# Layer 2 of a graph kernel: the gates' products spread over the adjacency groups, activations moved with them, statistics instructions for the norm

### Which function is being tuned?

```python
def _layernorm(x, eps=1e-05):
    m = jnp.mean(x, axis=-1, keepdims=True)
    v = jnp.var(x, axis=-1, keepdims=True)
    return (x - m) / jnp.sqrt(v + eps)

def _gru_cell(x, h, W_ih, W_hh, b_ih, b_hh):
    gi = x @ W_ih.T + b_ih
    gh = h @ W_hh.T + b_hh
    i_r, i_z, i_n = jnp.split(gi, 3, axis=-1)
    h_r, h_z, h_n = jnp.split(gh, 3, axis=-1)
    r = jax.nn.sigmoid(i_r + h_r)
    z = jax.nn.sigmoid(i_z + h_z)
    n = jnp.tanh(i_n + r * h_n)
    return (1.0 - z) * n + z * h

def _L2_gnn_ref(states, adj, ...):
    agg = adj @ states
    msg = jax.nn.relu(agg @ W_msg.T + b_msg)
    return _gru_cell(msg, states, W_ih, W_hh, b_ih, b_hh)

h = jnp.maximum(_layernorm(x), 0.0)      # ahead of layer 2
x = x + _L2_gnn_ref(h, adj, ...)
h = jnp.maximum(_layernorm(x), 0.0)      # ahead of layer 3
```

### What was edited?

In `late_layers` TensorE's six gate products, which followed group 2 in a row, follow one group each: groups 0, 2, 3, 4, 5 and 6 (the message product stays at group 1), and the transposes of the new state follow group 9 instead of 7. The sigmoid of r moves from g = 2 to 4, that of z from 3 to 6, the tanh from 4 to 7; VectorE's parts from 3, 5 and 8 to 5, 7 and 10. The norm is made with `bn_stats` and `bn_aggr` on VectorE, four each a block, in place of a reduction, a scaling, and four squares on ScalarE; its root moves from g = 10 to 11 and its scaling from 10 to 12, which is the strip's last iteration. GpSimd subtracts the mean where it added the negated mean, and starts on the variance's semaphore. The norm ahead of layer 2 is changed in the same way. Layer 0 keeps the old norm.

```diff
@@ -952,6 +952,75 @@
 
+def block_stats(step, dve, passed, x, parts, mv, stat, blocks):
+
+    for b in range(blocks):
+        last = dve.bn_stats(parts[:, b, :], x[:, b, :])
+    step(last)
+    dve.sem_inc(passed, 1)
+    for b in range(blocks):
+        last = dve.bn_aggr(mv[:, b, :], parts[:, b, :])
+    step(last)
+    return dve.tensor_scalar(stat[:, 0, :], mv[:, :, 1], EPS, None, ALU.add)
+
+
+def block_root(act, stat, var_ready, std_ready, turn):
+    act.wait_ge(var_ready, turn)
+    act.activation(stat[:, 1, :], stat[:, 0, :], ACT.Sqrt).then_inc(std_ready, 1)
+
+
+def inverse_std(step, dve, stat, std_ready, turn):
+    var, std, inv, total = (stat[:, k, :] for k in range(4))
+    dve.wait_ge(std_ready, turn)
+    step(dve.reciprocal(inv, std))
+    step(dve.scalar_tensor_tensor(total, inv, -0.5, var, ALU.mult, ALU.mult))
+    step(dve.tensor_tensor(total, total, inv, ALU.mult))
+    step(dve.scalar_tensor_tensor(inv, total, 1.5, inv, ALU.add, ALU.mult))
+
+
+STATS_STEPS = 2 + 4
+
+
+class FirstStats:
...
+    def begin(self, dve, step, g):
+        dve.wait_ge(self.x_loaded[g], 16)
+        if g >= 2:
+            dve.wait_ge(self.centred_ready, g - 1)
+        block_stats(step, dve, self.passed, self.x_of(g), self.parts, self.mv[:, g % 2], self.stat[:, g % 2], CB)\
+            .then_inc(self.var_ready, 1)
+
+    def centre(self, pool, g):
+        pool.wait_ge(self.var_ready, g + 1)
+        if g >= 2:
+            pool.wait_ge(self.h_ready, g - 1)
+        pool.tensor_tensor(self.centred[:, g % 2], self.x_of(g), over(self.mv[:, g % 2, :, 0], CB), ALU.subtract)\
+            .then_inc(self.centred_ready, 1)
+
+    def root(self, act, g):
+        block_root(act, self.stat[:, g % 2], self.var_ready, self.std_ready, g + 1)
+
+    def finish(self, dve, step, g):
+        inverse_std(step, dve, self.stat[:, g % 2], self.std_ready, g + 1)
+        dve.wait_ge(self.centred_ready, g + 1)
+        dve.scalar_tensor_tensor(self.h_of(g), self.centred[:, g % 2], 0.0, over(self.stat[:, g % 2, 2, :], CB), ALU.max, ALU.mult)\
+            .then_inc(self.h_ready, 1)
+
+
 def late_layers(nc, t, m, dram):
 
...
@@ -1005,7 +1073,7 @@
         W_MSG, W_I, W_H = 0, 1, 4
         w = lambda k: m.w_gru[:, k, :]
         as_nodes = lambda v: v.rearrange("p (b d) -> p b d", b=CB)
-        STEPS2 = 3 + NORM_STEPS
+        STEPS2 = 4 + STATS_STEPS
         STEPS3 = 2
 
         def streams(engine, body):
@@ -1070,16 +1138,29 @@
                     last = pe.transpose(to[:, b * P:(b + 1) * P], blocks[b], m.ident[:])
                 last.then_inc(ready, 1)
 
-            def gates(e):
+            def behind2(g, e):
                 h_e = h_t[:, bass.ts(e, CW)]
-
-                pe.matmul(hn_acc[:], w(W_H + 2), h_e, start=True, stop=True)
-                pe.matmul(r_acc[:], w(W_H), h_e, start=True, stop=False)
-                pe.matmul(z_acc[:], w(W_H + 1), h_e, start=True, stop=False)
-                pe.wait_ge(msg_ready, e + 1)
-                pe.matmul(r_acc[:], w(W_I), msg[:], start=False, stop=True).then_inc(r_acc_ready, 1)
-                pe.matmul(in_acc[:], w(W_I + 2), msg[:], start=True, stop=True).then_inc(n_acc_ready, 1)
-                pe.matmul(z_acc[:], w(W_I + 1), msg[:], start=False, stop=True).then_inc(z_acc_ready, 1)
+                if g == 0:
+                    if isinstance(e, int) and e == 0:
+                        pe.wait_ge(h2_out, NG)
+                    pe.matmul(hn_acc[:], w(W_H + 2), h_e, start=True, stop=True)
+                elif g == 1:
+                    pe.wait_ge(acc_out, e + 1)
+                    pe.matmul(side[:], w(W_MSG), agg[:, 0, :], start=True, stop=True).then_inc(msg_acc_ready, 1)
+                elif g == 2:
+                    pe.matmul(r_acc[:], w(W_H), h_e, start=True, stop=False)
+                elif g == 3:
+                    pe.matmul(z_acc[:], w(W_H + 1), h_e, start=True, stop=False)
+                elif g == 4:
+                    pe.wait_ge(msg_ready, e + 1)
+                    pe.matmul(r_acc[:], w(W_I), msg[:], start=False, stop=True).then_inc(r_acc_ready, 1)
+                elif g == 5:
+                    pe.matmul(in_acc[:], w(W_I + 2), msg[:], start=True, stop=True).then_inc(n_acc_ready, 1)
+                elif g == 6:
+                    pe.matmul(z_acc[:], w(W_I + 1), msg[:], start=False, stop=True).then_inc(z_acc_ready, 1)
+                elif g == 9:
+                    pe.wait_ge(gru_ready, e + 1)
+                    turn(node, [new[:, b * P:(b + 1) * P] for b in range(CB)], gru_turned)
 
             def project_sides(s, e3):
 
@@ -1108,16 +1189,7 @@
                     if s is not None:
                         group(s, k, g, h3 if layer3 else h2)
                     if e is not None:
-                        if g == 1:
-                            if isinstance(e, int) and e == 0:
-                                pe.wait_ge(h2_out, NG)
-                            pe.wait_ge(acc_out, e + 1)
-                            pe.matmul(side[:], w(W_MSG), agg[:, 0, :], start=True, stop=True).then_inc(msg_acc_ready, 1)
-                        elif g == 2:
-                            gates(e)
-                        elif g == 7:
-                            pe.wait_ge(gru_ready, e + 1)
-                            turn(node, [new[:, b * P:(b + 1) * P] for b in range(CB)], gru_turned)
+                        behind2(g, e)
                     if e3 is not None and g == 2:
                         project_sides(s, e3)
 
@@ -1140,19 +1212,17 @@
                 if g == 1:
                     act.wait_ge(msg_acc_ready, e + 1)
                     act.activation(msg[:], side[:], ACT.Relu, bias=m.b_msg[:]).then_inc(msg_ready, 1)
-                elif g == 2:
+                elif g == 4:
                     act.wait_ge(r_acc_ready, e + 1)
                     act.activation(r[:], r_acc[:], ACT.Sigmoid, bias=m.b_rz[:, 0:1]).then_inc(r_ready, 1)
-                elif g == 3:
+                elif g == 6:
                     act.wait_ge(z_acc_ready, e + 1)
                     act.activation(z[:], z_acc[:], ACT.Sigmoid, bias=m.b_rz[:, 1:2]).then_inc(z_ready, 1)
-                elif g == 4:
+                elif g == 7:
                     act.wait_ge(n_sum_ready, e + 1)
                     act.activation(n_in[:], n_in[:], ACT.Tanh, bias=m.b_ih[:, 2:3]).then_inc(n_ready, 1)
-                elif g == 9:
-                    norm_squares(act, x3, unused, stat, CB, mean_ready, squares_ready, e + 1)
-                elif g == 10:
-                    norm_root(act, stat, var_ready, std_ready, e + 1)
+                elif g == 11:
+                    block_root(act, stat, var_ready, std_ready, e + 1)
                 elif g == 12:
                     act.wait_ge(h3_ready, e + 1)
                     act.sem_inc(m.passed, 1)
@@ -1164,13 +1234,10 @@
                     act.activation(agg[:, 1, :], acc[1][:], ACT.Copy).then_inc(acc_out, 1)
                     return
                 if isinstance(s, int) and s == 0:
-                    first.squares(act, 0)
                     first.root(act, 0)
                     upper(s, 0)
                     upper(s, 1)
                     for g in range(NG):
-                        if g < NG - 1:
-                            first.squares(act, g + 1)
                         act.wait_ge(first.h_ready, g + 1)
                         act.activation(h2[0][:, g * CB:(g + 1) * CB, :], h2_group[:, g % 2], ACT.Copy).then_inc(h2_high_ready, 1)
                         if g < NG - 1:
@@ -1199,31 +1266,31 @@
                     .then_inc(low_ready, 1)
 
             def behind2(g, e, step):
-                if g == 3:
+                if g == 5:
                     dve.wait_ge(r_ready, e + 1)
 
                     step(dve.scalar_tensor_tensor(n_in[:], hn_acc[:], m.b_hh[:, 2:3], r[:], ALU.add, ALU.mult))
                     dve.wait_ge(n_acc_ready, e + 1)
                     dve.tensor_tensor(n_in[:], n_in[:], in_acc[:], ALU.add).then_inc(n_sum_ready, 1)
-                elif g == 5:
+                elif g == 7:
                     dve.wait_ge(n_ready, e + 1)
 
                     step(dve.tensor_tensor(diff[:], h_t[:, bass.ts(e, CW)], n_in[:], ALU.subtract))
                     dve.wait_ge(z_ready, e + 1)
                     step(dve.tensor_tensor(diff[:], diff[:], z[:], ALU.mult))
                     dve.tensor_tensor(new[:], n_in[:], diff[:], ALU.add).then_inc(gru_ready, 1)
-                elif g == 8:
+                elif g == 10:
                     x_e = x[:, bass.ts(e, CB), :]
                     if not (isinstance(e, int) and e == 0):
                         dve.wait_ge(x3_kept, e)
                     dve.wait_ge(gru_turned, e + 1)
                     step(dve.tensor_tensor(x3[:], x_e, as_nodes(node[:]), ALU.add))
-                    norm_mean(step, dve, x3[:], stat, mean_ready)
-                elif g == 9:
-                    norm_variance(dve, stat, squares_ready, var_ready, e + 1)
```

(39 more changed lines are left out.)

### What did one profiled run look like?

One profiled execution on the slowest core, in us unless ns is written; L12 is line 12 of the kernel. 1 busy time (PEld: TensorE's weight loads), 2 busy tenths in 40 slices (PEclk: granted clock), 3 DMA queues, 4 the chain that ended last, 5 costly groups with the idle time before them and its releaser, 6 DMA issues. The chain is left out here.

```text
span 2358.9 us, 60433 instructions
## 1 busy us (share of the span) xinstructions
PE 2157.7 (91%) x19383; PEld 1721.5 (73%) x19383; DVE 1799.2 (76%) x4419; ACT 1676.2 (71%) x3117; POOL 518.4 (22%) x182
## 2 busy tenths in 40 slices
PE   7988866999999999999999999999588988999998
PEld 7887854777777777777777777777456666888887
DVE  6445445887887778788887878788687777888887
ACT  5323224887887788788888888788677776777775
POOL 1000002433343333333333434330221111000000
PEclk9998977999999999999999999999899999999999
DMA  9878755444443444344444444442577777999997
GB/s 302 284 246 274 263 160 176 119 120 112 114 124 107 117 114 121 104 117 121 117 117 111 123 108 114 121 117 65 181 224 251 250 258 247 355 366 355 371 367 268
DMA packets 357706, 447.08 MB, mean 190 GB/s; under 512 B 19664, under 2 KB 201936, under 8 KB 357584
## 3 DMA queue, kind: packets, MB, share of 16 engines
q1 hardware_dynamic: 336768, 423.69, 57.2%
q10 hardware_dynamic: 20816, 22.16, 3.4%
HBM read 361.89 MB, written 83.89 MB: 189 GB/s over the span
## 5 line engine op out<-in xcount | busy, mean ns | idle before, releaser
L815 DVE CUSTOM_DVE_ANT_0 at_probs<-at_scores,at_mask 128x512 f32<-128x512 f32 x1024 | 703.9, 688 | 233.6 <-PE at_scores L660 178.8
L758 ACT ACTIVATE at_probs<-at_probs,at_neg 128x1024 f32<-128x1024 f32 x512 | 597.2, 1166 | 177.8 <-DVE at_neg L826 177.8
L645 POOL TENSOR_SCALAR at_mask<-at_a_in 128x1024 bf16<-128x1024 f32 x124 | 450.1, 3630 | 1117.0 <-DMA at_a_in<-adj_in 668.6
L660 PE MATMUL at_scores<-k_stack_sb,at_q_in 128*128 128x512 f32 x1024 | 508.2, 498 | 47.9 <-DVE at_top L815 47.7
L1198 DVE TENSOR_TENSOR ll_a_low<-ll_a_in,ll_a_high 128x1024 fp32r<-128x1024 f32 x384 | 471.9, 1267 | 92.5 <-ACT ll_a_high L1133 78.6
L697 PE MATMUL at_turned<-ident,at_probs 128*128 128x128 f32 x4096 | 537.2, 275 | 0.1
L697 PEld LDWEIGHTS at_turned<-ident,at_probs 128*128 128x128 f32 x4096 | 478.3, 141 | 28.5 <-issue 1.7
L1133 ACT ACTIVATE ll_a_high<-ll_a_in 128x1024 fp32r<-128x1024 f32 x384 | 396.0, 1055 | 91.2 <-PE ll_acc L1065 91.0
L783 ACT ACTIVATE at_probs<-at_turned 128x512 f32<-128x512 f32 x768 | 434.1, 604 | 28.1 <-PE at_turned L697 24.7
L1063 PE MATMUL ll_acc<-ll_a_high,ll_h_high 128*128 128x512 f32 x768 | 316.5, 412 | 39.0 <-DVE ll_a_low L1198 22.9
L672 PE MATMUL at_value<-at_probs,v 128*32 128x128 f32 x8192 | 333.4, 281 | 0.0
(11 more groups left out here) (173 smaller groups left out, 1707.8 us busy)
## 6 DMA issues: line engine op xcount, KB each, us to landing
ll_a_in<-adj_t SPq DMA_DIRECT2D x256, 512.0 KB, 5.0
l_a_in<-adj_in SPq DMA_DIRECT2D x64, 1024.0 KB, 8.3
at_a_in<-adj_in SPq DMA_DIRECT2D x128, 512.0 KB, 5.1
adj_t<-at_stage SPq DMA_DIRECT2D x128, 512.0 KB, 3.8
ll_a_in<-adj_in SPq DMA_DIRECT2D x128, 512.0 KB, 6.8
k_stack_sb<-k_parts ACTq DMA_DIRECT2D x32, 256.0 KB, 4.5
at_q_in<-q_parts SPq DMA_DIRECT2D x256, 32.0 KB, 4.0
l_x<-x_in SPq DMA_DIRECT2D x8, 256.0 KB, 8.9
```

The costliest lines, as they stand in the source:

```text
L645: pool.tensor_scalar(mask[:, k, c * SW:(c + 1) * SW], a_in[:, c * SW:(c + 1) * SW], 0.0, HIDE, ALU.is_equal, ALU.mult).then_inc(mask_ready, 1)
L660: pe.matmul(scores[p % 2][:], q_in[:, h, :], m.k_stack[:, h, p * CW:(p + 1) * CW], start=True, stop=True).then_inc(scores_ready, 1)
L758: act.activation(probs[:, h, c * SW:(c + 1) * SW], probs[:, h, c * SW:(c + 1) * SW], ACT.Exp, bias=neg[:, 1, h:h + 1], accum_out=sums[:, h ...
L815: dve.tensor_tensor_reduce(out=probs[:, h, part], in0=scores[p % 2][:], in1=mask[:, k, part], scale=1.0, scalar=LOWEST, op0=ALU.add, op1=A ...
```

### How fast was the old version?

| what | value |
|---|---|
| time, median of 3 runs | 2362.27 us (2360.6 to 2362.33) |
| the profiled execution: its time, its span | 2360.67 us, 2358.9 us |
| busy: PE, DVE, ACT, POOL | 2157.7, 1799.2, 1676.2, 518.4 us |
| high part of a group, ACT L1133, mean from 1590 to 2000 us | 1049 ns |
| low part of a group, DVE L1198, in a typical strip | 1.23 us |
| reduction, scalings of the norm, DVE L73, L74, L87, in a typical strip | 0.69, 0.17, 0.36 us |
| a square of the norm and the read of its sum, ACT L81 | 0.39, 0.19 us (4 each a block) |
| the norm's root, ACT L92, and its table load | 0.21, 1.28 us |
| scale of the norm, DVE L103; copy of the normed state, ACT L1159 | 0.69, 0.63 us |
| r, z, ACT L1145, L1148; the tanh, ACT L1151 | 0.69, 0.69, 0.73 us |
| low part of the normed state, POOL L1288 | 2.32 us |

### What was predicted before the run?

The prediction took ScalarE and VectorE, each running in order, as limits beside PE. Seven strips +3.5 us, the opening +2.5 and the strip behind the last chunk +2.5 made +8.5: 2371 us, range 2354 to 2382.

### Faster or slower?

Slower: a run takes 1.5% more time than it did.

The changed kernel takes 2397.34 us (median of 4 runs, 2396.84 to 2398.76) against 2362.3 us: slower by 35 us, a ratio of 1.0151 with a 95% interval of 1.0133 to 1.0168.

The account below looks back on a forecast made before the run.

Parts of the forecast that it names:

- The chain of a strip: In a strip, from z's product through norm and copy to the next split: 18.0 us plus some 0.3 of latencies.
- The product of z: In a strip, behind seven groups of about 1.4 us and seven products of 0.86: 15.6 us into the strip.
- Seven strips: Each strip was to take 33.9 us, 0.5 more than before; +3.5 us for the seven.
- The opening: Where VectorE is busy 51.42 of 55.00 us: +0.3 us for each of eight blocks, +2.5 us.
- The end: Strip behind the last chunk: PE's group 14 waits for the state's last low half, two iterations later; +2.5 us.
- The gates' spread: In a strip, removes six 0.86 us products in a row that stop ScalarE and VectorE; saving lost to the late norm.

### Why was the prediction wrong?

It forecast 2371 us, slower by 8.7, with a range up to 2382; measured was 2397.3 us, slower by 35. The direction and the order of the chain behind it held. The speed of TensorE behind its stop did not, and two smaller sizes did not.

**The main cause.** The norm's inverse and scale were moved to a strip's last iteration. ScalarE, in order, waits there 3.8 us for the scaled state before it may split the first group of the next strip, so TensorE stops for 3.4 us between strips, and its clock is then halved for 3.7 us. This one move made in the kernel before, with nothing else changed, took it to 2390.78 us, 28.2 slower, and its seven strips from 233.7 to 257.6 us, against 257.1 in the changed kernel. The same move taken back by one iteration in the changed kernel brought it to 2374.47 us, 22.9 of the 35 back. The statistics instructions alone in the kernel before left it at 2362.66 us, no difference. The wait as such is not the loss: with the statistics alone ScalarE waits 2.6 us at the same copy, but that wait ends 4.0 us before TensorE has finished the strip.

**The chain of a strip was right in order and nearly in length.** The prediction followed the work from TensorE's product for the gate z through the activations, the norm, the copy and the first split of the next strip, 18.3 us to the next strip's first product. Measured: the sigmoid of z starts at 1867.48 us, the next strip at 1886.34, so 18.9 us. The 0.6 missing lie between the statistics and the inverse: 2.5 us were put in (root, a high part, one low part), 3.1 were measured (1878.01 to 1881.14). Two low parts come there in a row, beside GpSimd's centring and copy, and I had slowed only the one beside GpSimd's later instruction. The Trainium skill, "SBUF — State Buffer", section "SBUF: two separate sides", says that a VectorE instruction with two SBUF inputs and a GpSimd instruction that reads SBUF take turns on a shared pair of ports. The trace agrees that both suffer: the low parts took 1.6 us each (3.21 for two) in place of 1.16 (3.49 for three in a row, without GpSimd), and GpSimd's copy beside them 1.60 us where it took 0.61 before, almost without a VectorE instruction beside it.

**The step that failed: the clock.** The product of z was put 15.6 us into the strip, with every product at the speed of before. (Seven groups of 1.4 us and seven products of 0.86 are 15.8; the sum was 0.2 short.) But the chain itself said that TensorE would stop near the strip's end, and I priced only the stop. Behind it products started 0.43 us apart instead of 0.23, at a granted clock of 0.54, for 3.7 us. The part of the strip up to z took 17.7 us (from 1886.34 to the sigmoid of z at 1904.00 us). So the strip was 17.66 + 18.86 = 36.5 us, where 33.9 had been forecast. With TensorE kept busy through the stop by products that nobody reads, the clock stayed at 1.00 and the seven strips took 244.8 us instead of 257.1, 1.8 less each. The Trainium skill, "TensorE: Matmul & The Clock Gate", section "HAM oscillation — how this bites in real kernels", describes this pattern: a wait for input that comes back with every tile lets the clock drop, and each tile then starts cold. These runs agree, with 0.54 behind the stop and 1.00 once it is filled. Seven strips were forecast at +3.5 us; they measured +23.4. Of the 19.9 us between, the clock makes 12.3, and the 0.6 of the low parts about 4; the rest is not taken apart.

**The opening was mis-sized.** Forecast +2.5 us, measured +7.3. The opening is the strip in which the norm of all nodes is made in eight blocks. The statistics of a block took the 1.5 us that I estimated. What they replace was taken at 1.2 us from a typical strip, where a scaling took 0.36 us. In the opening that scaling took 0.16 us, and reduction and scalings together 0.95 (1693.10 to 1694.05 us before). VectorE sets the pace there, and eight blocks went from 6.48 to 7.12 us each, 5.1 us together. With the statistics alone put into the kernel before, the opening grew by 5.4 us. The other 1.9 are not taken apart. One gate product of 0.86 us now stands ahead of the first message product. The half clock may have a part: over the last 10 us ahead of that product the granted clock was 1.00 before and 0.85 after, and where it was 0.91 there, with TensorE kept busy in the strips, the opening took 0.9 us less.

**The end was over-sized.** Layer 3's first strip waits for the last normed state, which now comes two iterations later. TensorE does wait longer for it, 6.5 us where it was 3.6, as forecast. I take it that the buffers fill during that wait, so that the stop behind the strip falls away; no run tests that. Forecast +2.5 us, measured +0.8.

**What was left out.** Layers 0 and 1, which are not changed, took 4.8 us more in the profiled run after than in the one before. With only the norm's tail moved they took 4.5 us more, with the statistics alone 4.5 as well, though that kernel's median did not rise, and with TensorE kept busy 1.8. I can't say what moves them. It is a part of the 36.2 us between the profiles, not of any mechanism here.

**The gates' spread.** The six products in a row made VectorE wait 3.6 us a strip, and spreading them was to give that back. The late tail alone gave strips of 257.6 us together, and the late tail with spread gates and statistics 257.1: no gain to be seen while the tail is late. With the tail one iteration earlier the strips took 239.0 us, against 231.8 with the statistics alone, the gates in a row and the tail at its old place. Which of the spread and the one iteration makes these 7.2 us, no run tells: the spread was not measured by itself.

### What carries over to other kernels?

When an engine that feeds TensorE runs in order, look at what is placed last in its loop body: here a wait there was paid by the first work of the next pass, and the slack of the four buffers did not cover it. Compare the end of the wait with the moment at which TensorE runs dry, not its length. When a forecast contains a stop of TensorE that comes back in every pass, and longer than those that the trace before shows at full clock (1.3 us here), price the half clock behind it too. Here it cost 1.8 us a strip beside a stop of 3.4. Take the price of what an instruction replaces from the stretch in which it is replaced.

### What did the runs show of the hardware?

- With the tail one iteration earlier the clock also fell, behind a stop of 1.88 us with one of 0.68 us some 3 us before it: products started 0.43 us apart. Behind the three stops near a strip's end in the kernel before, the longest 1.3 us, it stayed at 1.00.
- More work made the kernel faster: three products of 0.86 us behind each of eight strips, 20.6 us together, took 18.5 us off the median, and 12.3 us off the seven strips.
- Statistics instructions over 128x128 took 0.28 us each on average, and four in a row, overlapping, 0.87; four aggregates took 0.38 us.
- GpSimd's times differed with what VectorE did beside it: the low part of the normed state took 2.32 us before, with low parts on VectorE all the while, and 1.27 after, with VectorE idle for the first 0.7 us of it.
